# Experts' second bias carried with the first weights, row scaling six slabs ahead, normalization first in the step, foldings one expert a step, fills from memory

**Profiler page.** One profiled execution on the slowest core, in us unless ns is written; L12 is line 12 of the kernel. 1 busy time (PEld: TensorE's weight loads), 2 busy tenths in 40 slices (PEclk: granted clock), 3 DMA queues, 4 the chain that ended last, 5 costly groups with the idle time before them and its releaser, 6 DMA issues.

```text
span 2803.1 us, 62675 instructions
## 1 busy us (share of the span) xinstructions
PE 2489.5 (89%) x19950; PEld 2340.0 (83%) x19951; DVE 2075.3 (74%) x5754; ACT 1809.0 (65%) x2185; POOL 2029.8 (72%) x1592
## 2 busy tenths in 40 slices
PE   6839999999999999999999999886588888888887
PEld 5839999999999999999999999882577777777777
DVE  6999999999999999999999998674122222222222
ACT  3779999999999999999999973220222222222222
POOL 5779999999999999999999997775232332323323
PEclk9969999999999999999999999995799999999999
DMA  9000000000000000000000000411433333333332
GB/s 267 35 1 1 0 0 0 0 0 0 0 0 0 0 0 0 0 0 0 0 0 0 0 1 32 132 43 49 141 129 125 123 125 125 127 123 126 123 123 76
DMA packets 123642, 141.98 MB, mean 51 GB/s; under 512 B 14951, under 2 KB 76547, under 8 KB 123553
## 3 DMA queue, kind: packets, MB, share of 16 engines
q1 hardware_dynamic: 112450, 122.86, 13.3%
q0 software_dynamic: 9088, 17.14, 1.9%
q10 hardware_dynamic: 2016, 0.95, 0.1%
HBM read 36.35 MB, written 24.58 MB: 22 GB/s over the span
## 4 chain that ended last, share of the span: by engine, by line
DVE 54%; PE 29%; issue 9%; ACT 4%; another core or an unknown queue 2%; SPq 1%; DMA 0%; DVEq 0%; POOL 0%; POOLq 0%; ACTq 0%
DVE pair_stats L639 23%; DVE state L682 17%; PE psum L1244 12%; PE psum L1235 10%; DVE state L661 6%; PE psum L1072 3%; ACT adjT L1022 3%; PE psum L1062 2%; DVE it_vars L643 1%; DVE x_stats L639 1%; DVE resid L709 1%; DVE state L678 1%; DVE resid L669 0%; PE psum L1208 0%
## 5 line engine op out<-in xcount | busy, mean ns | idle before, releaser
L1072 PEld LDWEIGHTS psum<-w_ffn,turned 128*128 128x128 f32 x7680 | 1010.0, 192 | 36.1
L1072 PE MATMUL psum<-w_ffn,turned 128*128 128x128 f32 x7680 | 1013.6, 275 | 0.0
L495 POOL TENSOR_TENSOR it_rstd<-it_vars,minus_half 128x8 f32<-128x8 f32 x480 | 786.3, 1638 | 0.0
L498 POOL TENSOR_TENSOR state<-state,it_rstd 128x768 f32<-128x768 f32 x480 | 708.8, 1477 | 37.7
L639 DVE BATCH_NORM_STATS2 pair_stats<-state 128x6 f32<-128x256 f32 x1920 | 684.9, 417 | 0.0
L1062 PE MATMUL psum<-ident,state 128*128 128x128 f32 x4352 | 596.7, 281 | 72.3 <-DVE state L678 43.0
L574 POOL DMA_INDIRECT out_dram<-resid,adjT x156 | 161.3, 1034 | 554.5 <-DVE resid L909 544.1
L682 DVE SCALAR_TENSOR_TENSOR state<-state,psum 128x1024 f32<-128x1024 f32 x464 | 560.7, 1208 | 1.3 <-ACT state L943 0.7
L1022 ACT ACTIVATE adjT<-psum 128x512 f32<-128x512 f32 x312 | 186.4, 597 | 578.5 <-PE psum L1235 578.4
L1062 PEld LDWEIGHTS psum<-ident,state 128*128 128x128 f32 x4352 | 478.2, 143 | 90.8 <-issue 69.5
L936 ACT COPY turned<-psum 128x1024 f32<-128x1024 f32 x480 | 485.9, 1012 | 78.5 <-PE psum L1062 41.9
(11 more groups left out here) (192 smaller groups left out, 1710.0 us busy)
## 6 DMA issues: line engine op xcount, KB each, us to landing
adjT<-resid SPq DMA_DIRECT2D x312, 256.0 KB, 2.3
adjT<-sorted_rows SPq DMA_DIRECT2D x156, 66.5 KB
resid<-in_x_dram SPq DMA_DIRECT2D x16, 512.0 KB, 7.3
state<-in_adj_dram SPq DMA_DIRECT2D x16, 512.0 KB, 7.3
adjT_dram<-adjT SPq DMA_DIRECT2D x7, 512.0 KB, 3.7
adjT<-adjT_dram SPq DMA_DIRECT2D x7, 512.0 KB, 3.5
out_dram<-resid,adjT POOLq DMA_INDIRECT x156, 2.5
sorted_rows<-state,slot POOLq DMA_INDIRECT x128
```

What stands on the lines that cost most here:

```text
L495: nc.gpsimd.tensor_tensor(it_rstd[s % 8][:, :], it_vars[s % 4][:, :], minus_half[:, 0:TILES], ALU.pow).then_inc(it_pow, 1)
L498: nc.gpsimd.tensor_tensor(values[s][:, 0:POOL_TILES, :], values[s][:, 0:POOL_TILES, :], wide(it_rstd[s % 8][:, 0:POOL_TILES]), ALU.mult).t ...
L1072: last = nc.tensor.matmul(dst[:, t, :], stationary(t), moving(t), start=bias is None and m == 0, stop=m == len(terms) - 1, skip_group_chec ...
```

**Old kernel.**

| what | value |
|---|---|
| time, median of 3 runs | 2814.98 us (2808.33 to 2822.69) |
| the profiled execution's own time | 2804.9 us |
| its span | 2803.1 us |
| TensorE busy | 2489.5 us, 89% |
| VectorE busy | 2075.3 us, 74% |
| ScalarE busy | 1809.0 us, 65% |
| GpSimd busy | 2029.8 us, 72% |
| mean granted TensorE clock | 0.97 |

**Reference program.**

```python
x = x + gnn0(layernorm(x), adj)                 # softmax-weighted graph
x = x + ffn0(layernorm(x))                      # 30 steps of tanh, silu, layernorm, 128x128 product
x = x + relu(xn @ G[:D] + (adj @ xn) @ G[D:] + bias)     # xn = layernorm(x)
# mixture of experts on xt = layernorm(x): 8 experts, the top 2 of each token
weights, top_idx = top2(softmax(xt @ Wr + br))  # weights normalized to sum 1
xn = layernorm(xt)
h  = gelu((xn * g[e] + b[e]) @ W1[e] + b1[e])   # W1: 128 x 512 for each expert
y  = h @ W2[e] + b2[e]                          # W2: 512 x 128
out = x + sum of weights * y over the token's two experts
```

**Patch.** The copy of an expert's first weights carries the second bias, broadcast over the partitions, behind the weights (640 numbers a partition instead of 512); VectorE adds it from that copy and no longer loads the expert's number. A copy's buffer comes free with that addition. The row scaling runs six slabs ahead with twelve buffers. VectorE normalizes slab o + 3 ahead of finishing slab o - 1, and TensorE transposes behind a second product. The folding is one expert a slot from slot 14, with the first bias added by VectorE; the rank products stand at the end of a slot and the pipeline has one slot less. The fills are sent from a memory tensor, 10 by SyncE and 19 by ScalarE, as soon as the ends of the regions are known.

```diff
-        psW = [psum[:, 2 + j, :] for j in range(2)]
+        psW = psum[:, 7, :]
...
+        WB = H + D
+        w1_all = over_resid(0, 5).rearrange("p (e h) -> p e h", e=NE)
+        b1_all = over_resid(6, 4).rearrange("p (e h) -> p e h", e=NE)
...
-        FOLD_FROM = STREAMS + X3_LAG
+        FOLD_FROM = STREAMS - 2
-        GNN1_SLOTS = STREAMS + PLACE_LAG + 1
+        GNN1_SLOTS = STREAMS + PLACE_LAG
...
         def fill(queue, c):
...
-            queue.dma_start(dst, pad[:, :].bitcast(F32)).then_inc(pads_in, 16)
+            queue.dma_start(by_queue(dst), by_queue(pad_rows)).then_inc(pads_in, 16)
+
+        SP_FILLS = 10
@@ SyncE @@
-            sp.wait_ge(x3_ready, 4)
-            sp.dma_start(w1_all, E_W1.rearrange("e p h -> p e h")).then_inc(experts_in[0], 16)
-            sp.wait_ge(x3_ready, 8)
+            sp.wait_ge(pair_tables, 1)
+            sp.dma_start(pad_rows, pad[:, :].bitcast(F32)).then_inc(pad_out, 16)
+            sp.wait_ge(x3_ready, 5)
+            sp.dma_start(w1_all[:, :, 0:H], E_W1.rearrange("e p h -> p e h")).then_inc(experts_in[0], 16)
+            sp.dma_start(w1_all[:, :, H:WB], E_b2.partition_broadcast(P)).then_inc(experts_in[2], 16)
+            sp.wait_ge(x3_ready, 10)
+            sp.dma_start(b1_all, E_b1.partition_broadcast(P)).then_inc(experts_in[3], 16)
+            sp.wait_ge(x3_ready, 14)
             for e in range(NE):
                 sp.dma_start(w2_all[:, e], E_W2[e].rearrange("(c p) d -> p c d", p=P)).then_inc(experts_in[1], 16)
...
                 if u >= 8:
-                    sp.wait_ge(hidden_psum, u - 7)
+                    sp.wait_ge(y_biased, u - 7)
...
+            sp.wait_ge(pad_out, 16)
+            sp.wait_ge(ends_ready, 1)
+            for c in range(SP_FILLS):
+                fill(sp, c)
             sp.wait_ge(tables_ready, 1)
-            for c in range(0, PAIRS + 1, 2):
-                fill(sp, c)
             sp.wait_ge(w1_folded, NE)
-            for u in range(8):
+            sp.wait_ge(experts_in[2], 16)
+            for u in range(4):
                 load_weights(u)
...
             for n in range(4 + AHEAD):
                 load_rows(n)
+                if n in (2, 3):
+                    load_weights(2 * n)
+                    load_weights(2 * n + 1)
@@ GpSimd @@
-            for n in range(4):
+            for n in range(6):
                 scale(n)
             for n in range(SLABS):
-                if n + 4 < SLABS:
-                    scale(n + 4)
+                if n + 6 < SLABS:
+                    scale(n + 6)
                 store(n)
@@ VectorE @@
+            def fold_weights(e):
+                dve.wait_ge(fold_psum, e + 1)
+                nc.vector.scalar_tensor_tensor(w1_all[:, e, 0:H], w1_all[:, e, 0:H], params[:, e, 0:1], psW,
+                                               ALU.mult, ALU.add).then_inc(w1_scaled, 1)
...
+                nc.vector.scalar_tensor_tensor(w1_all[:, e, 0:H], b1_all[:, e, :], 1.0 / D, w1_all[:, e, 0:H],
+                                               ALU.mult, ALU.add).then_inc(w1_folded, 1)
...
                 for x in range(2):
-                    e = expert_of(i, o, x)
                     dve.wait_ge(y_psum, i * (2 * EACH) + (2 * o + x + 1))
-                    nc.vector.tensor_tensor(y_sum[x], psY[x], b2_all[:, bass.ds(e, 1), :].rearrange("p o d -> p (o d)"),
-                                            ALU.add).then_inc(y_biased, 1)
+                    nc.vector.tensor_tensor(y_sum[x], psY[x], w1_in_use[(2 * o + x) % 8][:, H:WB], ALU.add
+                                            ).then_inc(y_biased, 1)
...
                 for o in range(EACH):
+                    if not end or o < EACH - 3:
+                        normalize(i, o + 3)
                     if not first or o >= 1:
                         finish(i, o - 1, not first or o >= 5)
-                    if not end or o < EACH - 3:
-                        normalize(i, o + 3)
@@ ScalarE @@
-            act.wait_ge(tables_ready, 1)
-            for c in range(1, PAIRS + 1, 2):
+            act.wait_ge(pad_out, 16)
+            act.wait_ge(ends_ready, 1)
+            for c in range(SP_FILLS, PAIRS + 1):
                 fill(act, c)
@@ TensorE @@
-                        nc.tensor.matmul(psW[e % 2], fold_wide[:, e, :], w1_all[:, e, :], start=True, stop=False,
-                                         skip_group_check=True)
-                        nc.tensor.matmul(psW[e % 2], frac[0:1, :], b1_row[:, e, :], start=False, stop=True,
-                                         skip_group_check=True).then_inc(fold_psum, 1)
+                nc.tensor.matmul(psW, fold_wide[:, e, :], w1_all[:, e, 0:H], start=True, stop=True).then_inc(fold_psum, 1)
...
                 for o in range(2 * EACH):
                     first_product(i, o)
+                    if not first or o >= 2:
+                        second_product(i, o - 2, expert_of(i, o - 2))
                     if o % 2 == 0 and (not end or o < 2 * EACH - 4):
                         turn(i, o // 2 + 2)
-                    if not first or o >= 2:
-                        second_product(i, o - 2, expert_of(i, o - 2))
```

More of the change, by code:

```diff
@@ L88, in network @@
         psL = psum[:, 6, 0:TILES * NE].rearrange("p (t e) -> p t e", e=NE)
-        psR = psum[:, 7, 0:(TILES + 1) * PAIRS].rearrange("p (t e) -> p t e", e=PAIRS)
-        psW = [psum[:, 2 + j, :] for j in range(2)]
+        psR = psum[:, 6, 2 * P:2 * P + (TILES + 1) * PAIRS].rearrange("p (t e) -> p t e", e=PAIRS)
+        psW = psum[:, 7, :]
         psT = [psum[:, j, 0:3 * P].rearrange("p (v j) -> p v j", v=3) for j in range(2)]
@@ L193, in over_adjT @@
             return adjT_all[:, first:first + n].rearrange("p s t d -> p (s t d)")
[L195 to L199, removed]
+        WB = H + D
+        w1_all = over_resid(0, 5).rearrange("p (e h) -> p e h", e=NE)
+        fold_wide = over_resid(5, 1).rearrange("p (e d) -> p e d", e=NE)
+        b1_all = over_resid(6, 4).rearrange("p (e h) -> p e h", e=NE)
+        w2_all = over_resid(10, 4).rearrange("p (e c d) -> p e c d", e=NE, c=HC)
         y_out = [over_resid(14, 1)[:, D * q:D * (q + 1)] for q in range(4)]
[L201 to L204, removed]
+        diag = over_resid(15, 1)[:, 0:6 * P].rearrange("p (h v j) -> p h v j", h=2, v=3)
         turned_T = [over_resid(15, 1)[:, SLAB * j:SLAB * (j + 1)] for j in range(4)]
@@ L207, in network @@
         y_sum = [over_resid(15, 1)[:, D * (6 + j):D * (7 + j)] for j in range(2)]
-        row_scale = [sb(f"row_scale{j}", [P, 1]) for j in range(4)]
+        w1_in_use = [over_adjT(0, 5)[:, WB * q:WB * (q + 1)] for q in range(8)]
+        hidden = [by_tile(over_adjT(5, 2)[:, H * j:H * (j + 1)], HC) for j in range(4)]
+        rows_in = [over_adjT(7, 2)[:, ROW * q:ROW * (q + 1)] for q in range(EACH)]
+        row_scale = [sb(f"row_scale{j}", [P, 1]) for j in range(EACH)]
         psX = [psum[:, j, 0:SLAB] for j in range(2)]
@@ L213, in network @@
         sorted_rows = nc.dram_tensor("sorted_rows", (PAIRS * REGION + SLAB, ROW), F32, kind="Internal").ap()
+        pad_rows = nc.dram_tensor("pad_rows", (SLAB, ROW), F32, kind="Internal").ap()
         adjT_dram = nc.dram_tensor("adjT_dram", (AWAY, P, TILES * N), F32, kind="Internal").ap()
@@ L280, in network @@
         pair_tables = sem("pair_tables")
+        ends_ready = sem("ends_ready")
         centred_logits = sem("centred_logits")
@@ L288, in network @@
         fold_psum = sem("fold_psum")
+        w1_scaled = sem("w1_scaled")
         w1_folded = sem("w1_folded")
@@ L294, in network @@
         tables_ready = sem("tables_ready")
+        pad_out = sem("pad_out")
         pads_in = sem("pads_in")
@@ L367, in stages, with by_queue @@
                     yield base + j, j % STREAMS
+        def by_queue(rows):
+            return rows.rearrange("r c -> (r c)").rearrange("(q n) -> q n", q=16)
         def fill(queue, c):
@@ L534, in _ @@
                                         ).then_inc(x2_scaled, 1)
+                nc.gpsimd.tensor_copy(state[s][:, :, TOKEN].bitcast(I32), ids[:, s * TILES:(s + 1) * TILES])
             def scatter(s, tiles):
@@ L556, in _ @@
                         pool.wait_ge(route_step, ROUTE_STEPS * (s - 4) + 1)
-                    nc.gpsimd.tensor_copy(state[s][:, :, TOKEN].bitcast(I32), ids[:, s * TILES:(s + 1) * TILES])
                     pool.wait_ge(x3_var_ready, s + 1)
@@ L565, in scale @@
             def scale(n):
-                if n >= 4:
-                    pool.wait_ge(rows_normed, n - 3)
+                if n >= EACH:
+                    pool.wait_ge(rows_normed, n - EACH + 1)
                 pool.wait_ge(slab_in[n % EACH], 16 * (n // EACH + 1))
-                nc.gpsimd.tensor_tensor(row_scale[n % 4][:, :], rows_in[n % EACH][:, VAR:VAR + 1], minus_half[:, 0:1],
+                nc.gpsimd.tensor_tensor(row_scale[n % EACH][:, :], rows_in[n % EACH][:, VAR:VAR + 1], minus_half[:, 0:1],
```

(46 more changed lines are left out.)

**Forecast.** Loop: TensorE's products and transpose, some 3.75 us a slab, taken as 4.15 because floors (SyncE's issues, larger copies) are close. 2815 - 167 (loop) - 20 (ahead of it) = 2628, with an allowance 2635 us; range 2595 to 2710.

**Effect.** Run time went down by 8.7%.

The changed kernel takes 2569.1 us (median of 4 runs, 2568.17 to 2571.55), the kernel before 2812.61 us (median of 4 runs; the 2814.98 above is the median of the first three). The ratio is 0.9131, 95% interval 0.9105 to 0.9157: 243.5 us less.

A forecast was written before the change was run, and what follows sets the result against it.

The forecast's parts named there:

- allowance of 7 for a floor met in the loop: Expert loop: the sum 2628 us was raised to 2635 us in case a floor is met.
- neither wait would remain: Expert loop, TensorE beside the transpose: the 0.26 us wait for normalization and the 1.05 us after the transpose should both go.
- I take 4.15 us: Expert loop: a slab goes from 5.22 to 4.15 us, over 156 slabs 167 us less.
- floors that might be met: Expert loop: SyncE's issues (3.7 us for three) and copies with a quarter more bytes, called close to some 3.75 us a slab.
- its term for the stretch ahead of the loop: Ahead of the loop: some 25 us gained, about 5 given back by two more VectorE operations an expert, net 20 us.
- the loop should start some 25 us earlier: Ahead of the loop: foldings in full-clock slots, half the copies behind the first rows, fills ahead of the tables; 25 us.
- one cure: Expert loop: normalization first, no register loads on VectorE and a second product before the transpose together end both waits.
- The way that was named for a slower end: Expert loop: copies wait for the bias's use, arrival binds at 5.4 us a slab, about 2825 us; slower given 0.04.

**Why the prediction was wrong.**

The change made the kernel 243.5 us faster (2569.1 us against 2812.61, ratio 0.9131, 0.9105 to 0.9157); 180 us had been forecast, from 2815 to 2635, as 167 us in the expert loop and 20 ahead of it, less an allowance of 7 for a floor met in the loop. The profiled executions differ by 236.7 us, 229.5 in the loop and 7.2 ahead of it; the loop is counted from its first transpose to the end.

**The main cause is the end of TensorE's two gaps beside the transpose of each slab.** Before, TensorE waited 0.26 us for normalized rows, and then 1.05 us passed from the transpose to the next product, now 0.11 us. That 0.91 us of it is the register load of an expert number, exposed since the engine's sequencer had been held at the transpose, is read from rows: no run took the load out. Where a first product, which needs no such load, stood behind a transpose that had been waited for, it followed after 0.08 us. Moving one second product ahead of the transpose, and nothing else, took the kernel before from 2809.45 to 2578.67 us, its loop from 5.23 to 3.80 us a slab of the 3.76 of the whole change. Putting both orders back in the changed kernel gave 5.06 us a slab and 2769.51 us. That part of the forecast, that neither wait would remain, was right in its mechanism: TensorE is busy 200.00 of 200 us in the loop.

**The step that failed is the loop's new time, "I take 4.15 us".** The rows had given 3.75 us (two products 1.79 us apart, twice, and a transpose); 0.4 us were added for floors that might be met, SyncE's issues and the larger copies, and 7 us more in the sum for the same thing. No floor stood above the 3.75: a slab takes 3.68 us. The DMA share rose from 0.36 to 0.60 with TensorE never idle. SyncE's issues of rows come every 3.67 us in the changed kernel (2300.31, 2303.98) and it hardly waits any more, 1.5 us in 570: its three issues just fit into a slab, with no visible room. The forecast had 3.7 us for the three, which is below its own 4.15; the rows that it named, eight copies in 9.33 us and seven row loads in 6.98, give 2 x 1.17 + 1.00 = 3.3 us. The loop went from 815.9 to 586.4 us, 229.5 us less instead of 167. With 3.75 us kept, the forecast's own sum would have been 229 us for the loop and 2566 us in all. That this total is 3 us from the measured one would have been luck in part, since its term for the stretch ahead of the loop was off by 13 us.

**The step on the stretch ahead of the loop failed too, "the loop should start some 25 us earlier".** It started 7.2 us earlier (1980.01 against 1987.17). The last streams' end positions were known 7.6 us sooner (1939.28 against 1946.92), foldings included; but from there to the first transpose it took 40.7 us after and 40.3 before. The foldings had been put into slots at full clock, and half of them got there: four took 1.10 us of products each (as at 1865.00), and four 2.06 us each from 1905 us on (as at 1905.03), where the granted clock was 0.50. How much of the 7.6 us is due to the foldings, the first bias on VectorE or the shorter pipeline was not run apart. The forecast gave the filler rows' writes ("fills") no time in their new place. At the pace of before, 1.06 us each, ScalarE's 19 fills would have taken some 19 us; they took 34.3, started 17 us earlier and ended where they had ended, and the first rows waited for them. Sent from the on-chip tile as before, but still beside GpSimd's scatters of the last streams, they took 29.5 us: 2.3 us each while the scatters ran and 1.06 us each afterwards. On the same chip they took 32.2 us from memory. What was gained by starting earlier was lost beside the scatters. This error of some 13 us went against the other, so it did not make the miss.

**What the forecast bundled, the runs took apart.** It named VectorE's order, the loss of its register loads and TensorE's order as one cure. VectorE's register loads were worth nothing beside the new orders: with them put back the changed kernel took 2569.09 us. VectorE's order alone, on the kernel before, made it slower, 2873.27 against 2809.45 us, 5.67 us a slab: the scale it wants stood on GpSimd behind a store of 1.03 us, VectorE waited 2.51 us a slab, and TensorE's transpose 0.81 us instead of 0.26. With the scaling six slabs ahead, VectorE's order kept and its register loads gone, but TensorE's order put back, the kernel took 2564.73 us and 3.76 us a slab. So there are two full cures of the same stall, and the change holds both. That the six slabs of lead are what turns VectorE's order from a loss into a cure rests on the rows of these runs; the scaling was not run by itself, nor this order with the register loads in place.

The way that was named for a slower end, copies held until the bias is used and arriving late, did not come: TensorE waits for no copy. Its 5.4 us a slab had been worked out from no row.

The Trainium skill's page "Advanced Engine Details and Errata", section "Sequencer Loop", says that an engine's instructions are queued by the sequencer and that others can be read and queued while a control instruction runs, and "Engine Queue Depths" gives 64 for TensorE. The traces agree: with rows early and TensorE's old order, the next group's weight load starts at 2301.42 together with the transpose's product, though a register load stands between them in the program; the 0.91 us came only where the sequencer had been held. The Trainium skill's page "DMA: Bandwidth & Descriptors", section "Issuing engines are not separate DMA queues", says that transfers started by ScalarE, SyncE or GpSimd run on the same 16 DMA engines and interleave. The fills beside the scatters agree with that in kind, yet the DMA share there was 0.25 to 0.47, so the engines were not full; what stretched the distance of two fills from 1.06 to 2.3 us stays open. That it is the scatters is read from the moment at which the pace changes, in two kernels; no run had the fills there without them.

**What to carry to other kernels.**

Read a gap by what the engine's sequencer was doing: a short wait for a late operand (0.26 us) can cost several times its length (here 0.94 us more), because control work behind it, here a register load, is exposed. Before giving the producer a new order, try to put ready work ahead of the waiting instruction in the consumer; it was two lines and took off 231 us, where the whole change took off 243, while the producer's reorder alone lost 64 us because its own input stood behind a store on a third engine. And when a new time a step is worked out from dense rows, add a hedge for a floor only where a row shows that floor above the sum; widen the range instead of moving the middle.

**What the runs showed of the hardware.**

- Plain DMA issues from ScalarE came further apart beside GpSimd's indirect scatters: 2.3 us a fill against 1.06 us, at a DMA share of 0.32 to 0.40 in those 14 us. From the known ends of the regions to the first transpose it took 36.1 us with these fills from the tile and 38.7 to 40.7 us from memory, against 40.3 to 40.9 us with the fills behind the scatters.
- Fills from memory to memory in 16 pieces issued in 0.51 us and followed each other at 1.22 us; from the on-chip tile of 128 rows in 0.34 us and at 1.06 us.
- TensorE's fp32 products held 200.00 us busy of 200 at a granted clock of 1.00, with a register load for each second product and waits for each product, as long as no wait held its sequencer. Behind a transpose that had been waited for, the next product came after 1.05 us with a register load between, and after 0.08 us without one.
- SyncE issued two copies and one row load, each with a register load, every 3.67 us, waiting 1.5 us in 570.
